# Spreading the softmax sums of an 8-wide cross attention with one selector matmul

### What is the reference?

```python
q = x @ Wq; k = ctx @ Wk; v = ctx @ Wv            # 16 heads of width 8
scores = einsum('bhqd,bhkd->bhqk', q, k) / sqrt(8)
attn = softmax(scores, axis=-1)                   # over 1444 context rows
out = einsum('bhqk,bhkd->bhqd', attn, v)
x = x + out.reshape(B, 100, 128) @ Wo + bo
```

### What was edited?

A 128 x 128 selector is built once on GpSimd from the four columns that pick the sum rows. At the end of a step one float32 matmul with it puts each head's sum into all 32 rows of its group, straight into the 128 x 400 bank 3. VectorE then takes the reciprocal of all 128 x 400 values into SBUF (`rec`), after the score tiles of the step, and multiplies `osb` by that. The four sum matmuls, the reciprocal of 100 x 16, the sixteen spreading matmuls and the semaphore between them are gone.

```diff
+        sel = sb("sel", [128, 128])
...
-        rec = sb("rec", [S, 4, 4], F32, e8c)
+        rec = sb("rec", [128, GQ], F32, e8c)
...
-                        for e in range(4):
-                            last = pe.matmul(PS[0:S, 3, GQ + 4 * e:GQ + 4 * e + 4], osb[:, S * e:S * (e + 1)], sumrow,
-                                             start=True, stop=True)
-                        last.then_inc(sem("sums8"), 1)
-                    if s == RECIP + 1:
-                        wait(pe, "rec8", go, 1)
-                        for e in range(4):
-                            for j in range(4):
-                                last = pe.matmul(PS[32 * j:32 * j + 32, 3, S * e:S * (e + 1)],
-                                                 rec[:, e, j:j + 1].broadcast_to([S, 32]), ident[0:S, 0:S],
-                                                 start=True, stop=True, skip_group_check=True)
-                        last.then_inc(sem("bcast8"), 1)
+                        pe.wait_ge(sem("sel_built"), 1)
+                        pe.matmul(PS[:, 3, 0:GQ], sel[:, :], osb[:, :], start=True, stop=True).then_inc(sem("bcast8"), 1)
...
-                if out and s == RECIP:
-                    wait(dve, "sums8", go, 1)
-                    dve.reciprocal(rec[:, :, :], PS[0:S, 3, GQ:GQ + 16].rearrange("p (e j) -> p e j", j=4))\
-                       .then_inc(sem("rec8"), 1)
...
             if out:
                 wait(dve, "bcast8", go, 1)
+                wait(dve, "on8", go, 0)
+                dve.reciprocal(rec[:, :], PS[:, 3, 0:GQ]).then_inc(sem("rec8"), 1)
+                wait(dve, "rec8", go, 1)
                 dve.tensor_tensor(O8[:, :, cols(i - 1)], osb[:, :].rearrange("p (c q) -> p c q", q=S),
-                                  PS[:, 3, 0:GQ].rearrange("p (c q) -> p c q", q=S), ALU.mult).then_inc(sem("on8"), 1)
+                                  rec[:, :].rearrange("p (c q) -> p c q", q=S), ALU.mult).then_inc(sem("on8"), 1)
...
+            pool.tensor_copy(sel[:, :].rearrange("p (j e) -> p j e", e=32), sumrow.unsqueeze(2).broadcast_to([128, 4, 32]))\
+                .then_inc(sem("sel_built"), 1)
```

More of the change, by code:

```diff
@@ L184, in build @@
             ctx_loaded1=16, cn_loaded=16,
-            kproj=4, vproj=3, smax8=UNITS, nmT8=1, st8=4 * NT, pv8=NT, sums8=1, bcast8=1,
+            kproj=4, vproj=3, smax8=UNITS, nmT8=1, st8=4 * NT, pv8=NT, bcast8=1,
             scored1=3 * H, turned1=4 * NT, pv1=4 * NT, bcast1=4,
@@ L199, in build @@
             sync="ctx_loaded8 kcat_loaded mrow_loaded8 ctx_loaded1 cn_loaded",
-            tensor="kproj vproj smax8 nmT8 st8 pv8 sums8 bcast8 scored1 turned1 pv1 bcast1 self_scores self_turned self_pv",
+            tensor="kproj vproj smax8 nmT8 st8 pv8 bcast8 scored1 turned1 pv1 bcast1 self_scores self_turned self_pv",
             scalar="kh_done v_copied exp8 pv_copied8 exp1 high1 pv_copied1 self_exp self_pt",
```

### Where does the old version spend its time?

The page is one execution under the profiler, slowest core; times in us unless marked ns, Lnnn a source line. Parts: engine busy times, 40 slices in busy tenths (PEclk is TensorE's granted clock), DMA queues, the critical chain, the costliest instruction groups (busy, mean ns, idle before and its releaser), DMA issues.

```text
span 2429.8 us, 44374 instructions
## 1 busy us (share of the span) xinstructions
PE 2166.4 (89%) x14876; PEld 1475.7 (61%) x14876; DVE 1346.3 (55%) x2473; ACT 1272.5 (52%) x3428; POOL 378.3 (16%) x337
## 2 busy tenths in 40 slices
PE   6899997878899999999998778999987676999997
PEld 3566665444688788788874445666644443666654
DVE  5665660332677677677751447666612437666650
ACT  1455564641667666666651824555540551555653
POOL 4000100121221112111000731101000443001000
PEclk8899998979999999999998869999988777898998
DMA  4323212000000000000001023223200003232300
GB/s 100 70 58 74 57 38 83 1 0 28 20 20 11 15 16 20 12 10 11 1 1 45 1 55 84 57 57 75 48 1 30 1 9 84 57 84 58 72 14 7
DMA packets 20973, 90.35 MB, mean 37 GB/s; under 512 B 5866, under 2 KB 6414, under 8 KB 20366
## 3 DMA queue, kind: packets, MB, share of 16 engines
q1 hardware_dynamic: 20494, 87.25, 14.8%
q0 software_dynamic: 256, 0.19, 0.0%
HBM read 33.33 MB, written 0.41 MB: 14 GB/s over the span
## 4 chain that ended last, share of the span: by engine, by line
PE 79%; DVE 7%; issue 4%; DMA 4%; ACT 4%; SPq 1%; POOL 1%; DVEq 0%; ACTq 0%; POOLq 0%
PE PS L885 10%; PE PS L496 10%; PE PS L277 10%; PE PS L528 9%; PE PS L896 9%; PE PS L404 8%; PE PS L873 5%; PE PS L416 3%; PE PS L435 3%; PE PS L407 2%; DMA ctxT<-in_ctxT 2%; PE PS L685 2%; DVE mx L588 2%; PE PS L692 2%; ACT Pe L756 2%
## 5 line engine op out<-in xcount | busy, mean ns | idle before, releaser
L588 DVE TENSOR_REDUCE mx<-PS 128x1 f32<-128x482 f32 (+1 forms) x936 | 569.0, 650 | 276.0 <-PE PS L404 204.6
L551 ACT ACTIVATE PT<-PS 128x400 f32<-128x400 f32 (+1 forms) x1152 | 508.9, 507 | 382.8 <-PE PS L496 382.5
L404 PE MATMUL PS<-Kcat,Qbd 128*128 128x482 f32 (+1 forms) x864 | 393.6, 479 | 60.5 <-DVE mx L584 16.4
L496 PE MATMUL PS<-Qbd,Kcat 128*128 128x400 f32 (+1 forms) x1152 | 379.1, 379 | 10.7 <-ACT PT L551 10.1
L935 DVE TENSOR_REDUCE mx<-PS 100x1 f32<-100x482 f32 (+1 forms) x384 | 252.6, 658 | 161.3 <-PE PS L885 160.6
L916 ACT ACTIVATE P<-PS,shift 100x482 f32<-100x482 f32 (+1 forms) x384 | 254.1, 662 | 141.4 <-DVE shift L940 105.0
L496 PEld LDWEIGHTS PS<-Qbd,Kcat 128*128 128x128 f32 (+1 forms) x1152 | 218.2, 192 | 102.8 <-ACT PT L551 68.2
L404 PEld LDWEIGHTS PS<-Kcat,Qbd 128*128 128x128 f32 x864 | 172.2, 204 | 160.5 <-issue 74.1
L528 PE MATMUL PS<-PT,Vaug 128*32 128x200 f32 (+1 forms) x4608 | 258.7, 342 | 0.0
L923 ACT ACTIVATE Ph<-PS 128x400 fp32r<-128x400 f32 (+1 forms) x384 | 192.5, 501 | 73.6 <-PE PS L873 73.5
L945 DVE TENSOR_TENSOR Pl<-PS,Ph 128x400 fp32r<-128x400 f32 (+1 forms) x384 | 216.9, 565 | 8.5 <-ACT Ph L923 8.5
(11 more groups left out here) (145 smaller groups left out, 2904.9 us busy)
## 6 DMA issues: line engine op xcount, KB each, us to landing
Kcat<-kh SPq DMA_DIRECT2D x192, 180.5 KB, 3.9
Kcat<-kl SPq DMA_DIRECT2D x96, 180.5 KB, 5.1
ctxT<-in_ctxT SPq DMA_DIRECT2D x24, 541.5 KB, 4.2
raw<-in_ctxN SPq DMA_DIRECT2D x8, 576.0 KB, 3.6
raw<-in_ctxT SPq DMA_DIRECT2D x8, 541.5 KB, 4.1
WF<-in_wf SPq DMA_DIRECT2D x1, 4096.0 KB, 12.4
W<-in_w SPq DMA_DIRECT2D x1, 2688.0 KB, 9.4
W<-in_w SPq DMA_DIRECT2D x1, 1664.0 KB, 6.9
```

What stands on the lines that cost most here:

```text
L404: last = pe.matmul(out, Qbd[r][:, t // 3, q0:q0 + 128], Kcat[r][:, t // 3, part], start=True, stop=True)
L496: pe.matmul(PS[0:TC[c], 4 + k % 3, 0:GQ], Kcat[po][:, g, TO[c]:TO[c] + TC[c]], Qbd[po][:, g, :], start=True, stop=True).then_inc(sem("st8" ...
L551: act.activation(PT[0:TC[c], c % 2, GQ * g:GQ * (g + 1)], PS[0:TC[c], 4 + k % 3, 0:GQ], ACT.Exp, scale=S8).then_inc(sem("exp8"), 1)
L588: dve.tensor_reduce(mx8[0:rows, u // 3, u % 3:u % 3 + 1], PS[0:rows, u % 3, 0:MC[u % 3]], AX.X, ALU.max).then_inc(sem("max_read8"), 1)
```

### What were the times without the change?

| what | value |
| --- | --- |
| median of 3 runs | 2426.71 us (2422.45 to 2431.07) |
| profiled execution: its time, its span | 2431.5 us, 2429.8 us |
| granted TensorE clock, mean | 0.923 |
| TensorE busy | 2166.4 us, 89% |
| VectorE busy | 1346.3 us, 55% |
| ScalarE busy | 1272.5 us, 52% |
| GpSimd busy | 378.3 us, 16% |
| chain that ended last | PE 79%, DVE 7%, issue 4%, DMA 4%, ACT 4% |

### What was predicted before the run?

TensorE was taken as busiest, but at the seam the shift rows' DMA as what ends its wait. 3.6 us for 18 seams plus 4.5 us for three ends made 8.1 us slower: 2435 us, range 2424 to 2446.

### What happened to the run time?

Run time went up by 1.1%.

The changed kernel took 2454.01 us (median of 4 runs, 2450.35 to 2464.0) against 2427.67 us before: ratio 1.0114, 95% interval 1.0087 to 1.014, slower by some 26 us. The two profiled executions took 2450.35 and 2431.5 us, 19 us apart; the other 7 us come in with the runs that were not profiled.

A forecast was written before the change was run, and what follows sets the result against it.

The forecast's parts named there:

- That the matmuls taken away bring nothing at a seam: Seam between batch elements: sixteen spreading matmuls (0.89 us) go, but the wait for the shift rows' DMA takes the gain back.
- The price of the reciprocal, 2.55 us by 6 ns a column: VectorE at the seam: reciprocal of 400 columns instead of 16, estimated as 178 + 396 x 6 = 2.55 us.
- 18 seams alike, 0.2 us each, 3.6 us together: Seams inside the three attentions: slack just used up; handovers and three maxima queued behind the product cost 0.2 us each.
- the slack: At one seam, before the next key projection: product would end near 2155.23, key projection starts at 2155.22, slack just used up.
- the worst case: At the seam: more TensorE idle could stretch the lower-clock stretch behind it, up to 2446 us.
- The ends of the attentions: After each attention's last element nothing hides selector matmul and reciprocal: 3.5 to 3.9 us, some 1.5 more, three times: 4.5 us.

### Why was the prediction wrong?

The prediction was 2435 us (2424 to 2446), from 2427: it had the direction and the engine right and the size a third of what was measured, 8 us instead of 26. A step, below, is the time from one copy to `osb` to the next, one for each batch element; the seam between two steps is where the old sums are spread and the next scores begin.

**The main cause: the reciprocal of 128x400 on VectorE, 2.64 us, stands ahead of the product and of the next score maxima.** With only that reciprocal left out the changed kernel took 2419.65 us against 2454.01; with only such a reciprocal added to the kernel before, it took 2452.05 against 2428.81. With the same reciprocal behind the product, where only the queue of maxima stands behind it, it took 2425.69.

**That the matmuls taken away bring nothing at a seam: right at most seams.** The prediction read it from one seam, at which TensorE waited 0.47 us for the DMA of the shift rows. Of the twelve seams behind steps 1, 2, 4 and 5 only three had such a wait in the kernel before; at the others that DMA landed as the spreading matmuls ended. With fewer matmuls TensorE waits for it at all of them, 19.8 us over the whole kernel where it was 4.4, and the first score starts no more than 0.1 us earlier behind the copy (2.8 to 2.9 us at the full clock, 2.9 before). The selector is not worthless: without the reciprocal the kernel was 0.42% faster than before (0.9958, 0.9942 to 0.9975), 9 us. In the traces some 4 us are the ends of the attentions, where the sums' way from the copy to the product's end fell from 2.80, 3.32 and 2.80 us to 1.60. Another 5 us are the three steps behind the seam from step 3 to 4, at which TensorE stands for 3.5 to 5 us and the profile names nothing that ends it: 135.5 us together, where they took 140.5, in part at a higher granted clock (0.92 to 0.96 against 0.89 to 0.93).

**The price of the reciprocal, 2.55 us by 6 ns a column: right**, it measured 2.64.

**The step of the sum that failed: 18 seams alike, 0.2 us each, 3.6 us together.** They are of three kinds. Fifteen have a key projection behind them, which waits for the bank that the product reads. At twelve of these a step at the full clock became nearly 0.5 us longer: a median of 42.1 us, where it was 41.6 before and 41.8 without the reciprocal. The prediction had read the slack from one seam of the kernel before whose granted clock was 0.56; at the seven seams that ran at 1.00 what it could use up was a wait of 0.9 to 1.8 us for the context, ahead of the key projection. At the other three, from step 3 to 4, TensorE stood longer, in either kernel, and the key projection did not wait for the product.

The last three of the 18, from step 6 to step 7, have no key projection: nothing holds TensorE until it meets the maxima queued behind reciprocal and product. There it stood for 1.97 to 2.00 us, and in the third attention it then ran at a lower granted clock (0.83 over the 10 us around, 1.00 before). Those steps took 38.82, 38.80 and 39.13 us against 35.22, 36.50 and 35.51 before: 9.5 us together, where 0.6 had been put. With the reciprocal moved behind the product 6.8 of the 9.5 us stayed (36.98, 38.49 and 38.56 us): there it is the queue of maxima, more than the product, that TensorE waits for. The lower clock behind an idle TensorE had been named in the prediction as the worst case, but stood in the sum with nothing. Three more seams, from step 7 to 8, were not counted at all.

**The ends of the attentions: about right.** 1.5 us each, 4.5 us together, had been put; from the copy's end to the product's end they went from 2.80, 3.32 and 2.80 to 4.30 us, 4.0 us in all. That is a net of two terms: the reciprocal adds 2.7 us each, the selector path saves 1.2 to 1.7.

**What the profiles add up to.** Of the 18.3 us between the two profiled spans, 9.5 are the three steps 7, 4.0 the ends, 1.4 the steps after step 7, 0.8 the fifteen steps with a key projection, and 2.6 lie outside, where nothing was changed. The 0.8 is a net: the twelve steps became 3.6 us longer, single clock drops in either kernel mixed in, and the three behind the seam from step 3 to 4 became 2.8 us shorter.

**What the product's lateness is worth.** Putting the reciprocal behind the product, same work on VectorE, gave 2425.69 us, 28 us less than the changed kernel. The ends explain 3 x 2.7 = 8 us of that (an end is 1.60 us there, 4.30 in the changed kernel), the inner seams about 4, and step 7 some 3; the rest goes with the granted clock: that run's profile had 0.931 over the span, the changed kernel's 0.924, and the block between the attentions, which is the same in both, was 8 us shorter in it (1121.5 against 1129.5 us).

**What the clock of whole runs adds.** The medians are further apart than the profiles: 26 us against 19. Within one kernel a run's time goes with its mean granted clock: with the product ahead of the reciprocal 2417.06 us at 0.933 and 2440.52 at 0.922, in the changed kernel 2450.35 at 0.924 and 2464.0 at 0.915. A straight line through the 37 runs of the kernel before that were timed beside the experiments (0.917 to 0.927) gives 1.8 us for each 0.001. By that line, an estimate, the changed kernel's runs are some 19.5 us slower than the kernel before at the same clock, which is the 19 us of the profiles; the rest of the 26 goes with a lower mean clock, 0.922 in the median against 0.925. The same estimate puts the twelve reciprocals of the steps 1, 2, 4 and 5 alone at 5 us and the twelve others alone at 16 us over none, where the medians say 12 and 27 and the traces 4.0 and 15.5.

**What stays open.** Whether the longer waits lower the clock of whole runs, or these few runs drew a lower one, no run here settles. The four runs with a reciprocal added to the kernel before all had 0.919 to 0.921, where only 7 of the 37 without it had 0.921 or less; that speaks for the waits, but does not show it.

### What carries over to other kernels?

Before widening an operation to save a step, find what queues behind it on its own engine at every place where it stands, the first and last rounds of the pipeline too: 2.64 us cost about 0.5 us at a seam where TensorE had something else to wait for, and 3.2 us on average at the three that look the same in the code but have nothing else to wait for. Where there is slack, a delay costs by what exceeds it: no reciprocal brought 2419.65 us, half of one 2427.16 and all of it 2454.01. Read the slack at more than one seam, and the granted clock beside it. And if an operation must stay, place it behind what others wait for.

### What did the runs show of the hardware?

VectorE's reciprocal costs by the column at a steep rate: 178 ns for 4 columns, 1391 for 200, 2641 for 400, about 6.2 ns a column, while the product of 400 columns took 575 ns, 1.4 a column. The 200 and 400 were read from PSUM; 400 columns from SBUF took 2636 ns, so here the source hardly matters.

The Trainium skill, "VectorE: DVE Perf Modes", section "First, the fixed hardware budget", says that the reciprocal is an iterative divide whose step is repeated eight times, which agrees in direction with 6.2 against 1.4 ns a column; the repeats themselves no run here shows.

A stall of TensorE was paid for twice: behind waits of 0.94 and 1.99 us within five microseconds the granted clock of the 10 us stretch was 0.83, between the levels of 1.2 and 2.4 GHz, and sixteen matmuls that took 0.89 us before took 1.56. Up to 2341 us the clock was 1.00, from 2343 to 2345 us 0.50, the lower level. With the reciprocal behind the product the same step took 36.98 us in the one attention in which its mean clock stayed at 1.00, and 38.49 and 38.56 in the two in which it was 0.96; without a reciprocal it took 35.05 to 35.37 at 1.00. The stretches, of the changed kernel and then of the one before (us, then busy us and count of TensorE, its weight loads, VectorE, ScalarE and GpSimd, then granted clock, DMA share, GB/s):

```profile
2336.00:2346.00 10.00, 7.07 (x36) 4.39 (x35) 7.96 (x12) 3.67 (x9) 0.00 (x0) 0.83 0.00 1
2347.00:2357.00 10.00, 10.00 (x103) 6.47 (x99) 6.40 (x11) 6.92 (x18) 0.00 (x0) 1.00 0.01 2
```

```profile
2322.00:2332.00 10.00, 9.62 (x97) 6.45 (x98) 7.97 (x16) 4.97 (x12) 0.00 (x0) 1.00 0.01 4
```
